# Filter-mixing products moved from the sampling loop to the convolution chain

### What does this kernel compute?

```python
def _forward(x):                       # the five stages, each with a residual
    x = x + deformable_sampling(group_norm(x), ...)
    x = conv_chain(x, ...)             # 7 convolutions with batch norm and hard swish
    t = _to_tokens(x)
    t = t + linear_attention(_ln_t(t), ...)          # elu(q)+1, elu(k)+1, cumulative sums
    t = t + spectral_layer(_ln_t(t), sigma, phi, M_u, M_phi_plus, M_phi_minus, log_weights, gumbel)
    t = t + full_attention(_ln_t(t), ...)
    t = t + mixture_of_experts(_ln_t(t), ...)

def _compute_spectral(u, sigma, phi, Mpp, Mpm):      # of the spectral layer
    U_plus, U_minus = _stu_conv(phi, u, PADDED_SL)
    s = sigma ** SIGMA_POW
    out = jnp.einsum('btkd,k,kde->bte', U_plus, s, Mpp)
    out = out + jnp.einsum('btkd,k,kde->bte', U_minus, s, Mpm)
    return out

for i, frac in enumerate((1, 2, 4, 8)):              # four lengths, weighted by a softmax
    xi = x[:, :T // frac]
    si = _stu(xi, sigma, phi, M_u[i], M_phi_plus[i], M_phi_minus[i])
```

### What was edited?

The eight tap matmuls leave the sampling loop. They are called in the convolution chain in place of most of the idle matmuls, into PSUM banks 4 and 6, and ScalarE's eight copies stand between the loop's last copy and the first thing that ScalarE does for the convolutions. GpSimd still adds and subtracts the signs in chunks 7 to 10. The taps are split in two parts instead of eight pieces: the high parts by ScalarE behind the exponentials of the linear attention, the low parts by VectorE, one ahead of the denominators of the linear attention and one behind the split of the shifted tokens. The spectral matmuls run their three terms in another order. `mix` is loaded ahead of the stores of the taps. Each `token_std` begins with a square root of an unread value. The buffers move accordingly.

```diff
@@ buffers: taps, taps_hi now behind layer0, mixed_par and taps_half with room of their own @@
-        TAPS_AT = {b * NCH + k: (j,) for j, (b, k) in
-                   enumerate((b, k) for b in range(1, 6) for k in range(TURN_AT) if 1 <= NCH * (b - 1) + k <= 20 and (b, k) != (5, 1))}
-        TAPS_SPLIT_AT = tuple(range(30, 38))
+        FILTER_BANK = (4, 6)
+        TAPS_PARTS = (slice(16, 30), slice(0, 16))
@@ sync @@
+            sp.wait_ge(y_ps, B)
+            sp.dma_start(mix[:], mix_in).then_inc(mix_loaded, 16)
             for j in range(8):
...
-            sp.wait_ge(y_ps, B)
-            sp.dma_start(mix[:], mix_in).then_inc(mix_loaded, 16)
@@ gpsimd @@
-                        pool.wait_ge(mxy_ps, len(MXY_ORDER))
...
-                if q - AHEAD in TAPS_SPLIT_AT:
-                    pool.wait_ge(taps_hi_ready, TAPS_SPLIT_AT.index(q - AHEAD) + 1)
-                    nc.gpsimd.tensor_tensor(taps_piece(taps_lo, q - AHEAD), taps_piece(taps[:], q - AHEAD),
-                                            taps_piece(taps_hi[:].bitcast(F32), q - AHEAD), ALU.subtract).then_inc(taps_lo_ready, 1)
@@ vector @@
+            def low_taps(i):
+                dve.wait_ge(taps_hi_ready, i + 1)
+                a = TAPS_PARTS[i]
+                V.tensor_tensor(taps_lo[:, a], taps[:, a], taps_hi[:, a].bitcast(F32), ALU.subtract).then_inc(taps_lo_ready, 1)
+
+            low_taps(0)
             dve.wait_ge(pv2_ps, 1)
...
+            low_taps(1)
             step(V.tensor_copy(bias_parts[:], m_("expert_b")))
@@ scalar @@
-                for j in TAPS_AT.get(q, ()):
-                    act.wait_ge(taps_ps, j + 1)
...
-                if q in TAPS_SPLIT_AT:
...
             read_acc(B - 1)
+            for j in range(8):
+                act.wait_ge(taps_ps, j + 1)
+                n = P if j // 2 % 2 == 0 else HALF_ROWS - P
+                if j >= 2:
+                    act.wait_ge(taps_stored[j % 2], 16 * (j // 2))
+                A.activation(taps_half[0:n, j % 2, :], PS[0:n, FILTER_BANK[j % 2], :], ACT.Copy).then_inc(taps_read, 1)
 
             act.wait_ge(conv_ps, 1)
             A.activation(unread[:, 2:3], bn_std[:, 2:3], ACT.Sqrt)
...
                 A.activation(dst[:], PS[:, bank, :], ACT.Exp, bias=m_(bias)).then_inc(exp2_ready, 1)
+            act.wait_ge(taps_loaded, 16 * 16)
+            for a in TAPS_PARTS:
+                A.activation(taps_hi[:, a], taps[:, a], ACT.Copy).then_inc(taps_hi_ready, 1)
 
             def token_std(u):
+                A.activation(unread[:, 5 + u % 2:6 + u % 2], bn_std[:, 0:1], ACT.Sqrt)
@@ tensor @@
-            keep_clock(3, SUM)
+            pe.wait_ge(prod_ready, 4 * len(chunks))
+            filters(0)
...
             last.then_inc(conv_ps, 1)
-            keep_clock(6)
+            filters(1)
+            keep_clock(3)
             pe.wait_ge(conv_ready, 1)
             conv(1, [(c_("m0_cv1"), trunk[:])], T)
-            keep_clock(5)
+            filters(2)
             pe.wait_ge(conv_ready, 2)
             conv(2, taps3x3("m0_cv2"), T)
 
             M.matmul(PS[:, 2, 0:T], c_("m1_cv1"), trunk[:], start=True, stop=False).then_inc(trunk_read, 1)
-            keep_clock(3)
+            filters(3)
...
-            keep_clock(5)
+            filters(4)
...
-            keep_clock(5)
+            filters(5)
             pe.wait_ge(conv_ready, 7)
             conv(6, [(c_("cv4"), cat[:])], N)
 
-            keep_clock(9)
+            filters(6, 7)
             pe.wait_ge(conv_ready, 8)
...
-                for u, ws in ((u_hi, (taps_hi[:], taps_lo)), (u_lo, (taps_hi[:],))):
+                pe.wait_ge(taps_hi_ready, h + 1)
+                for term, (u, ws) in enumerate(((u_hi, taps_hi[:]), (u_lo, taps_hi[:]), (u_hi, taps_lo))):
...
+                    if term == 2:
+                        pe.wait_ge(taps_lo_ready, h + 1)
```

More of the change, by code:

```diff
@@ L104, in conv_attn_hybrid @@
         spec = sb("spec", [P, SPEC_W])
-        taps = sb("taps", [P, sum(SEGS) // 16, 4 * C])
-        taps_lo = taps[:].bitcast(F32R)
-        taps_hi = sb("taps_hi", [P, sum(SEGS) // 16, 4 * C], F32R)
         idle = sb("idle", [P, P])
@@ L115, in conv_attn_hybrid @@
         unread = sb("unread", [P, len(CONVS)])
+        taps_half = sb("taps_half", [P, 2, 512])
+        w_phi = sb("w_phi", [P, 2 * HALF_ROWS])
         def c_(name):
@@ L124, in z_ @@
             return spec[:, SPEC[name]]
+        all_sampled = sb("all_sampled", [P, B, N], until=layer0)
+        mixed_par = sb("mixed_par", [P, 2, 2 * 512], until=layer0)
         x_tok = sb("x_tok", [P, N], until=layer0)
@@ L208, in conv_attn_hybrid @@
         w_coef = sb("w_coef", [P, 1], until=layer0)
-        w_phi = sb("w_phi", [P, 2 * HALF_ROWS], until=layer0)
-        mixed_par = ln_all[:].rearrange("p (a b) n -> p a (b n)", a=2)
-        taps_half = sb("taps_half", [P, 2, 512], until=layer0)
         m_signs = img[:].rearrange("p (s b) k w -> p s (b k w)", s=2)
         layer0.close()
+        taps = sb("taps", [P, sum(SEGS) // 16, 4 * C])
+        taps_lo = taps[:].bitcast(F32R)
+        taps_hi = sb("taps_hi", [P, sum(SEGS) // 16, 4 * C], F32R)
         mix = sb("mix", [P, MIX_W])
@@ L755, in _ @@
             residual(B - 1)
-            for half in range(2):
-                dve.wait_ge(taps_stored[half], 16 * 4)
             def width(i):
@@ L1096, in _ @@
                     read_rows(b + 1, k - TURN_AT)
-                for j in TAPS_AT.get(q, ()):
-                    act.wait_ge(taps_ps, j + 1)
[L1099 to L1102, removed]
-                if q in TAPS_SPLIT_AT:
-                    if q == TAPS_SPLIT_AT[0]:
-                        act.wait_ge(taps_loaded, 16 * 16)
-                    A.activation(taps_piece(taps_hi[:], q), taps_piece(taps[:], q), ACT.Copy).then_inc(taps_hi_ready, 1)
-            read_acc(B - 1)
+            read_acc(B - 1)
+            for j in range(8):
[4 more added lines that the diff above has]
+                A.activation(taps_half[0:n, j % 2, :], PS[0:n, FILTER_BANK[j % 2], :], ACT.Copy).then_inc(taps_read, 1)
             act.wait_ge(conv_ps, 1)
@@ L1238, in transpose_rows @@
                 n = len(TRP) * b + i
-                done = sum(q < (b - 1) * NCH + TURN_AT + i for q in TAPS_AT)
-                if done:
-                    pe.wait_ge(taps_read, done)
                 if n >= 2:
@@ L1301, in project @@
                 pe.wait_ge(acc_read, b + 1)
-                done = sum(q < (b + 1) * NCH + TURN_AT for q in TAPS_AT)
                 if b == B - 1:
@@ L1346, in _, with filters @@
                     transpose_rows(b + 1, k - TURN_AT)
-                for j in TAPS_AT.get(q, ()):
+            columns_sum(len(chunks) - 1)
+            project(B - 1)
+            def filters(*js):
+                for j in js:
                     par, part, half = j // 4, j // 2 % 2, j % 2
@@ L1352, in _ @@
                         pe.wait_ge(w_phi_ready, 1)
-                    else:
-                        pe.wait_ge(taps_read, j)
-                    pe.wait_ge(rows_ready, len(TRP) * (b + 1))
+                    if j >= 2:
+                        pe.wait_ge(taps_read, j - 1)
                     n = P if part == 0 else HALF_ROWS - P
                     o = par * HALF_ROWS + part * P
-                    M.matmul(PS[0:n, TR, :], w_phi[:, o:o + n], mixed_par[:, par, half * 512:(half + 1) * 512],
+                    M.matmul(PS[0:n, FILTER_BANK[j % 2], :], w_phi[:, o:o + n], mixed_par[:, par, half * 512:(half + 1) * 512],
                              start=True, stop=True).then_inc(taps_ps, 1)
-            columns_sum(len(chunks) - 1)
-            project(B - 1)
             def conv(i, terms, cols):
@@ L1487, in _ @@
                 shift_tokens(i)
-            pe.wait_ge(taps_hi_ready, len(TAPS_SPLIT_AT))
-            pe.wait_ge(taps_lo_ready, len(TAPS_SPLIT_AT))
             base = [sum(SEGS[:i]) // 16 for i in range(NI)]
@@ L1497, in _ @@
                 half_blocks = range(h * NBLOCK // 2, (h + 1) * NBLOCK // 2)
-                for u, ws in ((u_hi, (taps_hi[:], taps_lo)), (u_lo, (taps_hi[:],))):
-                    if u is u_lo:
+                pe.wait_ge(taps_hi_ready, h + 1)
+                for term, (u, ws) in enumerate(((u_hi, taps_hi[:]), (u_lo, taps_hi[:]), (u_hi, taps_lo))):
+                    if term == 1:
                         pe.wait_ge(u_lo_ready, 2 * (h + 1))
+                    if term == 2:
+                        pe.wait_ge(taps_lo_ready, h + 1)
                     for x in half_blocks:
@@ L1503, in _ @@
                         t1 = (x + 1) * BLOCK
-                        products = [(w[:, base[seg] + i, :], PAD + s0 - 16 * i) for w in ws for i in range(t1 // 16)]
+                        products = [(ws[:, base[seg] + i, :], PAD + s0 - 16 * i) for i in range(t1 // 16)]
                         for i, (w, at) in enumerate(products):
                             last = M.matmul(PS[:, BLOCK_BANK[x], 0:B * (t1 - s0)], w, u[:, :, at:at + t1 - s0],
```

(4 more changed lines are left out.)

### What did one profiled run look like?

How to read it: one execution, slowest core, us unless ns; L and a number is a source line. 1 busy time by engine, 2 the same in 40 slices (tenths; PEclk the granted TensorE clock), 3 DMA queues, 4 the chain that set the end, 5 groups by cost and what they waited for, 6 DMA issues and landing times.

```text
span 351.4 us, 6358 instructions
## 1 busy us (share of the span) xinstructions
PE 310.3 (88%) x2384; PEld 209.4 (60%) x2384; DVE 228.4 (65%) x394; ACT 175.8 (50%) x350; POOL 133.8 (38%) x175
## 2 busy tenths in 40 slices
PE   7994778798999899988888879989989999999896
PEld 7662434243443444434434338778989999889776
DVE  4888497769777788777766663435766304464686
ACT  6674737657677585766858530014022302484400
POOL 5004785968649385674878832000000000000000
PEclk9998599999999999999999999999999999999999
DMA  5630001100101001039300004000000000000001
GB/s 181 215 37 1 0 1 69 55 30 0 59 2 38 21 24 34 0 72 150 34 1 2 0 8 164 0 2 1 2 0 4 1 2 2 0 0 2 0 3 30
DMA packets 23712, 10.93 MB, mean 31 GB/s; under 512 B 20930, under 2 KB 21954, under 8 KB 23426
## 3 DMA queue, kind: packets, MB, share of 16 engines
q1 hardware_dynamic: 23681, 10.53, 13.0%
HBM read 8.03 MB, written 2.49 MB: 30 GB/s over the span
## 4 chain that ended last, share of the span: by engine, by line
PE 58%; DVE 19%; ACT 9%; issue 8%; POOL 5%; DVEq 0%; ACTq 0%; POOLq 0%
PE PS L1281 10%; PE PS L1506 8%; PE PS L1293 7%; PE PS L1191 5%; PE PS L1265 4%; DVE prod L702 4%; PE PS L1366 3%; DVE mhat L695 3%; PE PS L1358 2%; ACT rows L1034 2%; PE PS L1568 2%; POOL mhat_lo L506 2%; PE PS L1309 2%; POOL tent_x L502 2%; PE PS L1605 2%
## 5 line engine op out<-in xcount | busy, mean ns | idle before, releaser
L702 DVE SCALAR_TENSOR_TENSOR prod<-tent_x,PS 128x1024 f32<-128x1024 f32 (+1 forms) x80 | 87.7, 1107 | 4.1 <-PE PS L1281 3.3
L1047 ACT ACTIVATE tent_x<-PS 128x512 f32<-128x512 f32 (+1 forms) x80 | 44.4, 554 | 42.3 <-PE PS L1267 42.0
L502 POOL TENSOR_SCALAR tent_x<-tent_x 128x512 f32<-128x512 f32 (+1 forms) x80 | 45.9, 579 | 40.3 <-ACT tent_x L1047 39.4
L1281 PE MATMUL PS<-mhat_hi,img_hi 64*128 64x512 f32 (+1 forms) x160 | 40.1, 497 | 12.6 <-DVE prod L702 12.6
L506 POOL TENSOR_TENSOR mhat_lo<-mhat,mhat_hi 128x512 fp32r<-128x512 f32 (+1 forms) x40 | 47.1, 1177 | 9.3 <-ACT mhat_hi L1054 6.9
L695 DVE SCALAR_TENSOR_TENSOR mhat<-PS,above 128x512 f32<-128x512 f32 (+1 forms) x40 | 25.4, 636 | 30.7 <-PE PS L1267 30.4
L1191 PE MATMUL PS<-idle 128*128 128x128 f32 x334 | 43.9, 285 | 1.0 <-POOL idle L476 1.0
L1191 PEld LDWEIGHTS PS<-idle 128*128 128x128 f32 x334 | 41.6, 199 | 3.8 <-issue 2.6
L1265 PE MATMUL PS<-rows,tables 56*128 56x512 bf16 (+1 forms) x80 | 29.9, 373 | 11.0 <-ACT rows L1034 4.8
L1293 PE MATMUL PS<-prod,deform 128*32 128x512 f32 (+1 forms) x320 | 39.2, 562 | 0.0
L1265 PEld LDWEIGHTS PS<-rows,tables 56*128 56x128 bf16 x80 | 7.5, 94 | 49.3 <-issue 22.2
(11 more groups left out here) (308 smaller groups left out, 539.4 us busy)
## 6 DMA issues: line engine op xcount, KB each, us to landing
taps<-taps_dram SPq DMA_DIRECT2D x16, 120.0 KB, 4.4
cblock<-cblock_dram SPq DMA_DIRECT2D x1, 1585.5 KB, 6.4
mix<-mix_dram SPq DMA_DIRECT2D x1, 1462.0 KB, 7.1
taps_dram<-taps_half SPq DMA_DIRECT2D x4, 256.0 KB, 2.1
taps_dram<-taps_half SPq DMA_DIRECT2D x4, 224.0 KB, 2.2
deform<-deform_dram SPq DMA_DIRECT2D x1, 788.5 KB, 5.5
img<-m_plus_dram SPq DMA_DIRECT2D x1, 512.0 KB
img<-m_minus_dram SPq DMA_DIRECT2D x1, 512.0 KB
```

Of the source, the lines that this page charges most:

```text
L502: nc.gpsimd.tensor_scalar(tent, tent, -1.0, 1.0, ALU.mult, ALU.add).then_inc(tent_ready, 1)
L702: V.scalar_tensor_tensor(prod[:, q % 2, 2 * k:2 * k + 2, 0:w], tent_x[:, q % NBUF, :, 0:w], 0.0, PS[:, SUM + 2 * k:SUM + 2 * k + 2, 0:w], ...
L1047: A.activation(tent_x[:, q % NBUF, half, 0:w], PS[:, REP_X, 0:w], ACT.Abs).then_inc(dist_x_ready, 1)
L1281: last = M.matmul(PS[:, SUM + 2 * k + half, 0:w], image[g, b, k, :], points[g, q % NBUF, 0:w], start=(i == 0), stop=(i == 2))
```

### What were the times without the change?

| what | value |
|---|---|
| time, median of 3 runs | 355.52 us (355.52 to 356.69) |
| the profiled execution | 353.52 us, its span 351.4 us |
| granted TensorE clock, mean | 0.985 |
| busy PE, DVE, ACT, POOL | 310.3, 228.4, 175.8, 133.8 us |
| chain that ended last, by engine | PE 58%, DVE 19%, ACT 9%, issue 8%, POOL 5% |
| eight tap matmuls L1358 | first at 68.50 us, the chain has 3.5% of 20 to 260 us there |
| copies of the taps L1102 | 8 of 572 to 600 ns, from 69.7 to 151.0 us |
| stores of the taps, issue to landing | 2.1 / 2.2 / 2.7 us (min / median / max) |
| loads of the taps | 16, 4.4 us each from issue to landing |
| load of `mix` | 1462 KB, 7.1 us |

### Faster or slower?

Run time went up by 0.84%.

The changed kernel takes 358.28 us (median of 6 runs, 357.65 to 360.1) against 355.52 us for the kernel before (median of 6, 354.8 to 356.69). The ratio is 1.0084, its 95% interval 1.0055 to 1.0112: 2.0 to 4.0 us slower. The profiled executions lie further apart, 357.77 us (span 355.7) against 353.52 us (span 351.4), because the one of the kernel before was faster than all six of its timed runs. So the traces say where 4.3 us went, and the medians say that about 2.8 of them are the usual difference.

The account below looks back on a forecast made before the run. It took TensorE, VectorE and ScalarE to share the sampling loop's cadence, with the tap matmuls hardly setting it. Costs of 3.4 us against gains of 3.1 us gave about 0.3 us slower, 355.8 us; range 353.0 to 359.0 us.

Parts of the forecast that it names:

- The loop: Sampling loop: moving the eight tap matmuls out gives back about 1.5 us, 1.0 us of it TensorE's wait for GpSimd's signs.
- the splits: Last image of the sampling loop: splitting the taps seems to stretch two steps, taken as 0.5 us to be gained.
- The early root: First and third token norm: the square root's table load leaves the path, 0.8 us gained in each, together 1.6 us.
- The delay of tA: Behind the loop: ScalarE's eight copies and the root's table load make hid, which tA waits for, late, costing 3.1 us.
- The first tap product in the convolution chain: Convolution chain: the first tap matmul takes 1.05 us against 0.86 us of idle ones, adding 0.2 us.
- The low part in VectorE's wait: VectorE's first low part of the taps, about 2.0 us in a wait of 2.04 us, adds 0.1 us.
- The clock: TensorE idle for 3 us ahead of tA: if its clock falls there, the time may pass 358 us.
- The loads of the taps: Behind the loop: stores and loads of the taps end near 247 us, long before the spectral stage.

### Why was the prediction right, and where it missed?

The prediction was 355.8 us, 353.0 to 359.0, with 0.32 for slower by over 0.5%; the kernel takes 358.28 us. The direction and the range held; the outcome that it held likeliest, within 0.5% (0.46), did not come, as the ratio is 1.0084. The sum of its terms missed by 2.5 us, and the term that was missing is known. That the direction held is luck in part: where the clock stays up the traces put the changed kernel 0.2 us ahead, not 0.3 us behind, and the five executions without the loss have a median of 355.0 us, against 355.38 us for the kernel before beside them.

The main cause of the slowdown is ScalarE's order behind the loop, and what it does to TensorE's clock. The copy hid, a sixth of the last convolution's output, which VectorE needs for tA, the input of the norm that follows, stands behind the eighth copy of the taps and behind the load of the root's table, and tA comes 2.87 us later relative to the last convolution. TensorE then stands idle for 3.52 us, and in the profiled execution its granted clock is at half, 1.2 GHz, for most of the time from 236 to 244 us (0.57 on average), which costs 2.94 us more up to the end of that norm. With the table asked for ahead of the copies, one line moved, the kernel took 353.42 us, 0.9908 of the kernel before (0.9872 to 0.9944); and the kernel before with a pause of 2.7 us ahead of hid and one idle product fewer took 362.07 us, 1.0192 of it. In the two profiles delay and clock cost 5.8 us, and the loop and the two roots give back 3.6; the small steps add 0.5, and a second slow stretch, told below, 1.6, which makes 4.3.

- The loop. The eight tap products were said to be nearly free there, but for the first, 1.0 us, and the splits 0.5 us: together 1.5 and not the 8.4 us that the chain has on them. Measured: 1.1 us at the first tap product (the column sum behind it went from 71.27 to 70.21 us while the one ahead of it stayed within 0.1), nothing that shows at the others (up to 182 us the lead stays 1.05 us), and 0.9 us at the splits (two steps of 4.13 and 4.20 us are 3.66 and 3.78), 1.95 us in all, and 2.0 us between the means of five profiles with the taps moved and three without. The mechanism held, the term of the splits was too small by 0.4 us.
- The early root, 0.8 us in each of two token norms: measured 0.83 and 0.84 us. Added alone to the kernel before, it gave the same 0.83 us at the first norm. The Trainium skill, "ScalarE: Activation LUTs", section "What ACT_TABLE_LOAD costs", puts the load at about 1283 ns; the trace agrees, with 1.28 us. The page adds a drain of about 1380 ns for every switch to a different set; here none shows, as the load starts when the copy ahead of it ends, at 232.71 us, and ScalarE's next instruction starts at 234.01 us, 1.30 us later.
- The delay of tA, 3.1 us: measured 2.87 us. The copies, the table load and hid stand in the predicted order, and the size was right to 0.2 us.
- The first tap product in the convolution chain, 0.2 us: the step up to the last convolution cost 0.12 us in all. The low part in VectorE's wait, 0.1 us: nothing, it ended at 260.06 us, before its successor at 260.16.
- The clock. This is the step that failed. The prediction named TensorE's idle time ahead of tA as a risk, with a time that may pass 358 us, and left the fall of the clock out of the sum, at nothing; in most executions, by their times, it comes, and in the profile it costs 2.94 us. 11 of 16 executions of the changed kernel took 357.65 us or more, the other five 354.31 to 355.69 us, and the profiles of one of each group show the clock at 0.57 and at 1.00 from 236 to 244 us behind the same 3.52 us of idle time. With the idle time cut to 2.00 us, or filled with idle products, or cut to 0.70 us with hid ahead of the last two copies, none of 23 executions took more than 355.75 us or had a mean clock under 0.970. These 23 ran on another chip than ten of the 16, and the changed kernel was not run there; the clock did fall on that chip, as the kernel before with the early root had 0.966 in one execution. With 13 idle products in the gap, and tA as late as ever, the kernel took 353.76 us, 0.99 of the kernel before. What in TensorE's work decides between the two cases was not found. The Trainium skill, "TensorE: Matmul & The Clock Gate", section "What's actually happening", says that the gate judges TensorE's activity in a window that runs free of the kernel, so that the point where the clock rises at the start varies from run to run. The two profiles of the changed kernel fit with that: the same idle time, once with the fall and once without. That the position of this window is the reason is not shown by any run here.
- The loads of the taps, said to end near 247 us: ScalarE got them at 250.97 us, and between 251.7 and 252.8 us in four other profiles of kernels with the moved taps. In the changed kernel that is hidden. In the kernel with hid ahead of the last two copies it is not: VectorE's low part ran until 256.4 us, in front of the denominators, and 1.7 us of the lead were lost.
- What stays open: a second slow stretch, from 301 to 305 us, costs 1.63 us in the trace of the changed kernel. TensorE was busy with no gap ahead of it, so it is not the wait for tA. Kernels without the moved taps had it too, the kernel before with the early root for one (clock 0.68 and 0.64 in the two windows from 295 to 305 us), and the profile of the kernel before did not. Taken off the 4.3 us between the two profiles it leaves 2.7, close to the 2.8 of the medians; that most executions of the kernel before have this stretch too would fit, but only one was profiled. What decides whether it comes was not found.

With 13 idle products in the gap, so that the clock is kept, and everything else as changed, the last sum of the trace is 0.2 us ahead of the kernel before: 1.67 us from the loop and two times 0.8 us from the root stand against 2.9 us at tA and 0.2 us elsewhere. The sum of the prediction said 0.3 us behind.

### What carries over to other kernels?

ScalarE served its instructions in order here: hid started at 234.12 us, though its input was ready at 231.19. So work that is put ahead of a small instruction others wait for has to be costed as a delay of that instruction, with the table load that used to run in the shadow. Where TensorE's fillers are replaced by real work, look at what is left when the real work ends early or its successor comes late: here, in the profile with the gap of 3.52 us and the slow clock behind it, the clock cost about as much again (2.94 us) as the delay (2.87 us), and 11 of 16 executions have a time of that kind. The chain's share of a line is not what its removal gives back: here 8.4 us of products gave 1.1 us, all of it at the first, which had waited for GpSimd.

### What did the runs show that was not expected?

- The same idle time of 3.52 us ended in a halved clock in one profiled execution and in an undisturbed one in the other, and the two cases make two groups of times some 3 us apart. A median of six runs can sit wholly in one of them (358.28 us) and a median of ten between them (356.7 us).
- The clock fell to half at 301 us while TensorE was busy in every window of 1 us ahead of it, behind 3.65 us of products with 32 columns each and in the first of the idle products. The idle products then took 6.78 us instead of 5.16 in the kernel before and, being ahead of the transposes in TensorE's queue, held them up by 1.63 us: the filler was on the path.
- The 16 loads of the taps, 4.2 us each from issue to landing, were issued from 235.35 us on and were complete only at 250.97 us.
